# First transfers in order, and lower parts of output weights on GpSimd, in a gated cross-attention and int4 feed-forward block

## What was changed

The context, the rope table and the mask move from ScalarE's queue into SyncE's, between the first weights. Queries of group 1 are taken piece by piece, as those of group 0 were. The first rotation no longer stands behind the mask. The loads of the down scales move behind the first exponentials, and the splitting and spreading of scales begin one step later. The down weights are loaded later in the queue. GpSimd makes the lower parts of the output weights in place of VectorE, and groups 5 and 6 are made in three passes too. The output product is cut in upper and lower parts. The last three tiles of scales are spread behind the last output product, the last two of them multiplied in behind the lower parts of the second layer norm. The products with zeros, which keep TensorE busy, are fewer.

```diff
--- before.py
+++ after.py
@@ -53,13 +53,14 @@
 WO_PIECES = REP * D // PIECE
 HK = KT // 2
 QKV_SLOTS, WO_SLOTS = 9, 8
-IN_PARTS = range(1, 5)
+IN_PARTS = range(1, 7)
 V_BUFFERS = 4
 AHEAD = 3
 LO_ROW = 32
 LAG = 3
-WARM_UP = 56
-KEEP_CLOCK, KEEP_CLOCK_EARLY = 44, 12
+DOWN_BEHIND = ((), (0,), (1,), (2,), (), (3,), (4, 5, 6), ())
+WARM_UP = 52
+KEEP_CLOCK, KEEP_CLOCK_EARLY = 32, 8
 EPS = 1e-5
 STATISTICS, NORM = 2, 6
 MASKED = -1e9
@@ -123,8 +124,9 @@
         ps_s, ps_pT, ps_oT, ps_scale, ps_y = ps[:, 4, :], ps[:, 5, :], ps[:, 5, :], ps[:, 6, :], ps[:, 7, :]
         ps_last_y = (ps[:, 2, 0:D // 2], ps[:, 3, 0:D // 2])
         ps_last_pT, ps_last_oT = ps[:, 0, :], ps[:, 1, :]
-        ps_idle, ps_xT = ps[:, 4, 0:P], ps[:, 3, :].rearrange("p (k t) -> p k t", k=KT)
+        ps_last_scale = (ps[:, 5, :], ps[:, 4, :])
+        ps_idle, ps_last_idle, ps_xT = ps[:, 4, 0:P], ps[:, 7, 0:P], ps[:, 3, :].rearrange("p (k t) -> p k t", k=KT)
         ps_x1T = [ps[:, bank, 0:HK * S].rearrange("p (k t) -> p k t", k=HK) for bank in range(2)]
         ps_gate_up = [ps[:, bank, :].rearrange("p (k t) -> p k t", k=KT) for bank in (0, 1, 2, 3, 4, 5, 7)]
         ps_ffn, ps_last_ffn = ps[:, 6, :], (ps[:, 0, 0:D // 2], ps[:, 1, 0:D // 2])
@@ -176,11 +178,15 @@
 
         def turned_bank(g):
 
-            return ps_pT if g < KV - 1 else ps_last_pT
+            return ps_pT if g < KV - 2 else ps_last_pT
 
         def attended_bank(g):
 
             return ps_oT if g < KV - 1 else ps_last_oT
+        def scale_bank(t):
+            return ps_last_scale[t - FT + 2] if t >= FT - 2 else ps_scale
 
         def gate_up_bank(j, u):
 
@@ -210,9 +216,17 @@
                 sp.dma_start(down_w[:, 2 * j:2 * j + 2, :].bitcast(I32).rearrange("p t o -> p (t o)"), down_d[:, j, :]).then_inc(down_in[j], 16)
 
             sp.dma_start(x[:], x_d).then_inc(x_in, 16)
-            for g in range(AHEAD):
-                for piece in range(QKV_PIECES):
-                    load_qkv(g, piece)
+            sp.dma_start(cT[:].rearrange("p k t -> p (k t)"), ctx_d).then_inc(ctx_in, 16)
+            load_qkv(0, KEYS_VALUES)
+            load_qkv(0, QUERIES[0])
+            sp.dma_start(rope[:].rearrange("p a h -> p (a h)"), rope_d).then_inc(rope_in, 16)
+            load_qkv(0, QUERIES[1])
+            load_qkv(1, KEYS_VALUES)
+            sp.dma_start(mask[:], mask_d).then_inc(mask_in, 16)
+            for piece in QUERIES:
+                load_qkv(1, piece)
+            for piece in range(QKV_PIECES):
+                load_qkv(2, piece)
             for g in range(KV):
                 if g + AHEAD < KV:
                     for piece in range(QKV_PIECES):
@@ -221,8 +235,8 @@
                     if later < KV:
                         for piece in range(WO_PIECES):
                             load_wo(later, piece)
-                if g < PAIRS:
-                    load_down(g)
+                for j in DOWN_BEHIND[g]:
+                    load_down(j)
             for half in range(2):
                 cols = slice(half * D // 2, (half + 1) * D // 2)
                 sp.wait_ge(y_added, half + 1)
@@ -232,7 +246,6 @@
         @block.scalar
         def _(act):
             act.dma_start(ident[:], ident_d).then_inc(ident_in, 16)
-            act.dma_start(cT[:].rearrange("p k t -> p (k t)"), ctx_d).then_inc(ctx_in, 16)
 
             def standard_deviation(steps):
 
@@ -248,13 +261,14 @@
             standard_deviation(STATISTICS)
             act.wait_ge(x_turned, 1)
             nc.scalar.activation(xT[:], ps_xT, ACT.Copy).then_inc(xT_done, 1)
-            act.dma_start(rope[:].rearrange("p a h -> p (a h)"), rope_d).then_inc(rope_in, 16)
-            act.dma_start(mask[:], mask_d).then_inc(mask_in, 16)
             load_table(ACT.Exp, 1)
-            act.wait_ge(s_rows_clear, 1)
-            down_s = down_s_d.rearrange("j (t o) -> (j t) o", t=2)
-            act.dma_start(s_rows[0:FT, :], down_s).then_inc(s_hi_in, 16)
-            act.dma_start(s_rows[LO_ROW:LO_ROW + FT, :], down_s).then_inc(s_lo_in, 16)
+            def load_down_scales():
+                act.wait_ge(s_rows_clear, 1)
+                down_s = down_s_d.rearrange("j (t o) -> (j t) o", t=2)
+                act.dma_start(s_rows[0:FT, :], down_s).then_inc(s_hi_in, 16)
+                act.dma_start(s_rows[LO_ROW:LO_ROW + FT, :], down_s).then_inc(s_lo_in, 16)
 
             def copy_probs(g):
                 act.wait_ge(p_turned, g + 1)
@@ -311,6 +325,7 @@
             copy_values(0)
             copy_values(1)
             exponentials(0)
+            load_down_scales()
             copy_values(2)
             normalise_probs(0)
             copy_values(3)
@@ -333,7 +348,11 @@
                 exponentials(n - 1)
                 copy_probs(n - 2)
                 normalise_probs(n - 1)
+                if n == KV - 1:
+                    output_weights_hi(n - 1, [0])
                 copy_attended(n - 2)
+                if n == KV - 1:
+                    output_weights_hi(n - 1, [1])
                 if n == 5:
                     gate_factors()
             copy_probs(KV - 2)
@@ -431,7 +450,7 @@
 
                 dve.wait_ge(down_in[t // 2], 16)
                 dve.wait_ge(scale_spread, t + 1)
-                nc.vector.tensor_tensor(down_w[:, t, :], ps_scale, down_w[:, t, :].bitcast(I32), ALU.mult).then_inc(down_scaled, 1)
+                nc.vector.tensor_tensor(down_w[:, t, :], scale_bank(t), down_w[:, t, :].bitcast(I32), ALU.mult).then_inc(down_scaled, 1)
 
             def last_probs():
 
@@ -456,14 +475,6 @@
                 dve.wait_ge(rotated, 3 * (g + 1))
                 nc.vector.tensor_tensor(qkT[:, g % 2, :], qkT[:, g % 2, :], rope_b[:], ALU.add).then_inc(roped, 1)
 
-            def output_weights_lo(g, pieces=range(WO_PIECES)):
-                for piece in pieces:
-                    i = g * WO_PIECES + piece
-                    dve.wait_ge(wo_hi_done, parts_of(g, piece))
-                    nc.vector.tensor_tensor(wo_lo[:, g % 2, piece, :], wo_w[:, i % WO_SLOTS, :], wo_hi[:, g % 2, piece, :].bitcast(F32),
-                                            ALU.subtract).then_inc(wo_lo_done, 1)
             def attended_lo(g):
                 dve.wait_ge(oT_done, g + 1)
                 nc.vector.tensor_tensor(oT_lo[:, g % 2, :], attended_bank(g), oT_hi[:, g % 2, :].bitcast(F32), ALU.subtract).then_inc(oT_lo_done, 1)
@@ -486,10 +497,9 @@
                 nc.vector.reciprocal(inv_sum[:, g % 2, :], row_sum[:, g % 2, :]).then_inc(inv_done, 1)
 
             dve.wait_ge(rope_in, 16)
+            rotate(0)
             dve.wait_ge(mask_in, 16)
             nc.vector.tensor_scalar(allowed[:], mask[:], 0.0, None, ALU.not_equal).then_inc(allow_done, 1)
-            rotate(0)
-            split_scales()
             for n in range(1, 4):
                 if n >= 2:
                     invert_sums(n - 2)
@@ -497,23 +507,26 @@
                 mask_scores(n - 1)
                 row_maximum(n - 1)
             invert_sums(2)
-            scale_down(0)
             for n in range(4, KV):
                 attended_lo(n - 3)
-                output_weights_lo(n - 3)
                 mask_scores(n - 1)
                 row_maximum(n - 1)
-                scale_down(2 * n - 7)
+                if n == 4:
+                    split_scales()
+                else:
+                    scale_down(2 * n - 9)
                 rotate(n)
                 invert_sums(n - 1)
-                scale_down(2 * n - 6)
+                scale_down(2 * n - 8)
 
             mask_scores(KV - 1)
             row_maximum(KV - 1)
-            scale_down(FT - 5)
+            attended_lo(KV - 3)
+            scale_down(FT - 7)
             invert_sums(KV - 1)
             last_probs()
-            for t in range(FT - 4, FT - 1):
+            attended_lo(KV - 2)
+            for t in range(FT - 6, FT - 3):
                 scale_down(t)
 
             dve.wait_ge(y_done, KV - 1)
@@ -526,11 +539,13 @@
                 ordered(lambda: nc.vector.bn_stats(stats[:, half, :], x[:, cols]))
             row_statistics(1, 2)
             normalise(x1_normed, 2)
-            scale_down(FT - 1)
+            scale_down(FT - 3)
             for half in range(2):
                 tiles = slice(half * HK, (half + 1) * HK)
                 dve.wait_ge(fT_hi_done, half + 1)
                 nc.vector.tensor_tensor(fT_lo[:, tiles, :], ps_x1T[half], fT_hi[:, tiles, :], ALU.subtract).then_inc(fT_lo_done, 1)
+            scale_down(FT - 2)
+            scale_down(FT - 1)
             dve.wait_ge(gate_up_s_in, 16)
 
             def last_groups(j, u):
@@ -589,11 +604,12 @@
             nc.gpsimd.memset(eps[:], EPS).then_inc(eps_set, 1)
             nc.gpsimd.memset(scores[:], MASKED).then_inc(filled, 1)
 
-            last_wo_in = (wo_in[(KV * WO_PIECES - 1) % WO_SLOTS], 16 * (KV * WO_PIECES // WO_SLOTS))
-            for j, (done, passed) in enumerate(((kv_done, 6), (kv_done, 8), (q_done, 8)) + (last_wo_in,) * (PAIRS - 3)):
```

(118 more changed lines are left out.)

## The computation

```python
def dequant(q, s, g=128):            # q int4 values, s one scale per 128 inputs
    O, In = q.shape
    return (q.reshape(O, In // g, g) * s[:, :, None]).reshape(O, In)

def attention(query, context, mask, wq, wk, wv, wo):     # 32 query heads, 8 key/value heads of 128
    q, k = rope(heads(query @ wq)), rope(heads(context @ wk))
    v = heads(context @ wv)
    scores = einsum('bhgqd,bhkd->bhgqk', q, k) / sqrt(128)
    w = softmax(where(mask, scores, -1e9))
    return merge(einsum('bhgqk,bhkd->bhgqd', w, v)) @ wo

def ffn(x, gate_q, gate_s, up_q, up_s, down_q, down_s):  # 512 -> 1792 -> 512
    h = silu(x @ dequant(gate_q, gate_s).T) * (x @ dequant(up_q, up_s).T)
    return h @ dequant(down_q, down_s).T

# x, context (8, 128, 512) float32
x = x + tanh(g_xattn) * attention(layernorm(x), context, mask, wq, wk, wv, wo)
x = x + tanh(g_ffn) * ffn(layernorm(x), gate_q, gate_s, up_q, up_s, down_q, down_s)
```

## Baseline

| what | before |
|---|---|
| time, median of 2 runs | 137.96 us (137.55 to 138.36) |
| profiled execution: its time, its span | 137.6 us, 135.8 us |
| spans of the 8 cores | 134.4 to 135.8 us |
| TensorE busy | 127.2 us (94%) |
| VectorE busy | 89.8 us (66%) |
| ScalarE busy | 65.6 us (48%) |
| GpSimd busy | 12.7 us (9%) |
| DMA busy share from 12 to 92 us | 0.98 to 1.02 |
| TensorE's granted clock, 12 to 20 us and 20 to 28 us | 0.92 and 0.87 |

### Profiler output for the unedited kernel

The page is one execution under the profiler, slowest core; times in us unless marked ns, Lnnn a source line. Parts: engine busy times, 40 slices in busy tenths (PEclk is TensorE's granted clock), DMA queues, the critical chain, the costliest instruction groups (busy, mean ns, idle before and its releaser), DMA issues.

```text
span 135.8 us, 2604 instructions; the slowest of 8 cores (134.4 to 135.8 us)
## 1 busy us (share of the span) xinstructions
PE 127.2 (94%) x989; PEld 105.7 (78%) x989; DVE 89.8 (66%) x180; ACT 65.6 (48%) x201; POOL 12.7 (9%) x19
## 2 busy tenths in 40 slices
PE   6979859999989999999999999999999999999991
PEld 6869859999954998898899799755468898766560
DVE  3600077849494599698698698754066789986942
ACT  4060000046565965655566506373061699987600
POOL 3000000000000000010000011002300025355000
PEclk9999977999999999999999999999999999999999
DMA  3999999999999999999999999992999930000002
GB/s 113 199 335 316 311 330 338 333 335 320 327 345 341 298 286 286 286 302 273 274 333 321 319 322 299 201 206 66 145 116 138 156 71 5 0 2 5 0 0 77
DMA packets 9284, 29.64 MB, mean 218 GB/s; under 512 B 1436, under 2 KB 2076, under 8 KB 9272
## 3 DMA queue, kind: packets, MB, share of 16 engines
q1 hardware_dynamic: 7200, 25.17, 57.4%
q0 software_dynamic: 1008, 3.67, 17.9%
q10 hardware_dynamic: 1064, 0.64, 2.4%
HBM read 32.88 MB, written 0.26 MB: 244 GB/s over the span
## 4 chain that ended last, share of the span: by engine, by line
PE 64%; DVE 12%; DMA 11%; ACT 6%; issue 2%; SPq 2%; POOL 1%; ACTq 0%; DVEq 0%
PE ps L647 15%; DMA qkv_w<-in_wqkv 11%; PE ps L804 8%; PE ps L710 8%; PE ps L701 6%; PE ps L793 4%; PE ps L681 4%; DVE rope_b L452 4%; PE ps L638 3%; PE ps L636 3%; PE ps L666 3%; PE ps L768 3%; ACT probs L296 2%; PE ps L690 2%; DVE qkv_w L542 2%; PE ps L621 2%
## 5 line engine op out<-in xcount | busy, mean ns | idle before, releaser
L647 PE MATMUL ps<-xT,qkv_w 128*128 128x128 f32 x224 | 27.9, 286 | 2.2 <-DMA qkv_w<-in_wqkv 2.2
L647 PEld LDWEIGHTS ps<-xT,qkv_w 128*128 128x128 f32 x224 | 27.2, 202 | 2.3 <-issue 2.3
L296 ACT ACTIVATE probs<-scores,neg_max 128x128 f32<-128x128 f32 x32 | 12.4, 390 | 22.7 <-DVE neg_max L482 22.7
L542 DVE SCALAR_TENSOR_TENSOR qkv_w<-ps,gate_up_s,qkv_w 128x128 f32<-128x128 f32 x56 | 15.4, 341 | 3.0 <-ACT qkv_w L362 3.0
L362 ACT ACTIVATE qkv_w<-ps,gate_up_s 128x128 f32<-128x128 f32 x56 | 15.0, 390 | 2.2 <-PE ps L793 2.2
L452 DVE SCALAR_TENSOR_TENSOR rope_b<-ps,rope 64x640 f32<-64x640 f32 x16 | 13.2, 822 | 3.0 <-PE ps L647 2.6
L434 DVE TENSOR_TENSOR down_w<-ps,down_w 128x512 f32<-128x512 f32 x14 | 9.6, 684 | 6.1 <-PE ps L690 6.0
L304 ACT ACTIVATE probs<-probs,inv_sum 128x128 f32<-128x128 f32 x28 | 8.9, 390 | 9.6 <-DVE inv_sum L486 9.5
L793 PE MATMUL ps<-fT_lo,gate_up_w 128*128 128x128 f16 x112 | 13.0, 219 | 0.0
L793 PE MATMUL ps<-fT_hi,gate_up_w 128*128 128x128 f16 x112 | 13.0, 219 | 0.0
L586 POOL DMA_DIRECT2D gate_up_w<-in_gate_up_q x7 | 3.9, 562 | 90.6 <-PE ps L638 76.6
(11 more groups left out here) (76 smaller groups left out, 194.7 us busy)
## 6 DMA issues: line engine op xcount, KB each, us to landing
qkv_w<-in_wqkv SPq DMA_DIRECT2D x24, 512.0 KB, 16.3
wo_w<-in_wo SPq DMA_DIRECT2D x16, 512.0 KB, 19.5
down_w<-in_down_q SPq DMA_DIRECT2D x7, 512.0 KB, 20.6
gate_up_w<-in_gate_up_q POOLq DMA_DIRECT2D x7, 512.0 KB, 10.2
x<-in_x SPq DMA_DIRECT2D x1, 256.0 KB, 3.2
cT<-in_ctx_t ACTq DMA_DIRECT2D x1, 256.0 KB, 7.0
y_out<-x SPq DMA_DIRECT2D x2, 128.0 KB, 1.9
rope<-in_rope ACTq DMA_DIRECT2D x1, 128.0 KB, 7.5
```

Of the source, the lines that this page charges most:

```text
L296: last = nc.scalar.activation(probs[:, g % 2, h, :], scores[:, g % 2, h, :], ACT.Exp, bias=neg_max[:, g % 2, h:h + 1], accum_out=row_sum[: ...
L542: last = nc.vector.scalar_tensor_tensor(part, gate_up_bank(j, u)[:, 2 + k, :], gate_up_s[:, 2 * j + tile, r, 2 + k:3 + k], part, ALU.mult, ...
L647: last = nc.tensor.matmul(ps_kq[g % 2][:, (h + 1) * S:(h + 2) * S], queries_of(g, h, kt), xT[:, kt, :], start=(kt == 0), stop=(kt == KT - 1))
```

## Forecast, written ahead of the run

TensorE was taken to bound the kernel from about 39 us on, transfers and the VectorE and ScalarE chain before that. Terms 3 + 0.5 + 0.7 = 4.2 us took 137.96 to about 133.8 us, range 131.8 to 136.4.

## On the chip

Run time stayed within half a per cent, up by 0.5%.

The kernel became a little slower: 138.52 us median of 40 runs, beside 138.04 us of the kernel before in 39 runs. The ratio is 1.005, with a 95% interval of 1.0032 to 1.0067. The prediction had been 133.8 us.

What follows compares the result with a forecast made beforehand.

Steps and rivals of the forecast that it cites:

- GpSimd keeps up: Output weights: GpSimd needs about 2.5 us for a lower part, 5 us for a group, and a group lasts 10.8 us.
- slowed rotations: Strongest way to the other side: GpSimd's parts slow VectorE's rotations, six groups each wait 0.7 us or more; about 139 us.
- The start: Queries of group 1 by piece 2.7 us, earlier last piece about 1 us, less the scale loads: net about 3 us.
- the mask: Start: VectorE's first rotation waited for it until 17.61 us and no longer does; part of the about 1 us added.
- The scale loads on ScalarE: Start: two loads behind the first exponentials, an issue taking 0.86 us, delay the copy of values the next rotation needs.
- The middle: Two spreads of scales leave busy TensorE, 0.5 us; groups 5 and 6 in three passes, 0.7 us remaining of 1.4 us.
- The three passes of an output product: Groups 5 and 6 take 2.76 us in place of 3.44 us each, 1.4 us together.
- two spreads: Two spreads of scales at 0.24 us move from busy TensorE to the idle stretch after the last output products: 0.5 us.
- ScalarE's extra upper parts: Two more of 1.05 us each between the last attention steps, ahead of the last exponentials; half of 1.4 us lost as waiting.
- The feed-forward stage: Moves as a whole, its two later scalings filling a 1.28 us gap on VectorE; nothing gained or lost.

## Looking back

### Why the prediction was wrong

The forecast was 133.8 us and faster with a chance of 0.76; measured were 138.52 us against 138.04 us, a ratio of 1.005 (1.0032 to 1.0067). The step that failed is the one on GpSimd and the moved splitting. GpSimd's new work was judged only by whether it keeps up, and both its effect on VectorE and the new place of the splitting stood in the sum at nothing. The runs showed a loss of 3.2 us there.

**The main cause.** The change moved the splitting of the down scales, four short VectorE operations, from 21 us to 47 us, into the very step in which GpSimd now makes four lower parts of the output weights on end. Three of them then lasted until GpSimd's running part was through: 1.40, 2.49 and 2.34 us in place of 0.42, 0.41 and 0.15 us. The rotation of group 4 and the scales came late, TensorE waited 1.80 us for the scales, and it fell back by 3.2 us or more on every core (3.15 us at its second spread of scales on the slowest). With only the splitting moved to an idle stretch of VectorE ahead of GpSimd's first part, the kernel took 134.88 us (ratio 0.979, 0.972 to 0.986), 3.6 us less than the change as made. With the splitting left in place and the lower parts of groups 1 to 4 returned to VectorE, it took 134.15 us (ratio 0.975, 0.964 to 0.986), and the same four operations had their old durations. Either undoing is enough, so it is the meeting that costs, not the place of the splitting by itself and not that GpSimd's parts come late.

The Trainium skill has the rule in "SBUF — State Buffer", section "Who interferes with whom": VectorE shares a pair of ports with GpSimd. An instruction of VectorE with two inputs in SBUF contends with a GpSimd instruction that reads SBUF, and one in a two-port mode, which a cast can take, contends with GpSimd too; the later one waits for the whole of the other. The traces agree on which operations are hit: the casts and the operations with both inputs in SBUF stretched to about the end of a GpSimd part or beyond it, while beside such parts those that read attended values, scores or keys from PSUM kept 0.69, 0.75 and 0.82 us. In which mode the casts ran, no run here shows.

**"GpSimd keeps up" was right and was not the question.** The forecast compared 5 us for two parts with the 10.8 us of a group, and a part did take 2.4 us. With the lower parts of groups 1 to 4 moved to GpSimd and nothing else, on the kernel before, 138.16 us was measured once, beside 137.89 to 138.04 us, and the stretch from the second rotation to the last output products kept its 75.7 us on all eight cores. What was missing is a list of the VectorE operations that would run beside GpSimd, and the look at what else the diff had put into that step. The forecast named slowed rotations as the way to the other side, with 139 us. The time came out near that, but by luck: the loss fell on the splitting, which no term of the sum mentioned, in one step and not in six.

**The start: 3 us forecast.** With the start alone on the kernel before, the second rotation began 3.3 us earlier on the median core (20.3 us in place of 23.6 us). The size held, the reasons did not. The forecast took half of the 5.43 us that the queries of group 1 lasted, to be run while their second piece was under way. But 5.43 us was one core at the low clock; the other seven took 3.81 us, and after the change they still run on end in 3.7 to 3.8 us. What went was TensorE's wait for these weights (0.2 to 2.3 us by core, none with the start alone) and, on seven cores, a second rotation that stood behind the mask, the first rotation and the splitting on VectorE. The forecast named the mask; that moving the splitting away helps the start was not in it. The scale loads on ScalarE, charged with about 0.7 us, cost nothing (6.69 us from the second rotation to the third, 6.68 us before). In the changed kernel the slowest core won only 1.65 us. It idled 1.64 us before its first weights landed, was granted 0.50 of full speed, and spent 2.05 us on products that take 1.13 us at full clock. Sixteen products with zeros in that gap, added to the kernel with the splitting moved, brought 134.88 us down to 133.49 us. The forecast had not asked what the new order of transfers, with a shorter warm-up, does to the gap before the first product.

**The middle: 0.5 and 0.7 us forecast.** The three passes of an output product took 2.76 us as forecast, and two spreads left the path. With the splitting moved and the start filled, the stretch from the second rotation to the last output products took 74.8 us on every core, against 75.7 us before: 0.9 us won in place of 1.2 us. The missing part lies in a second meeting of the same kind: the last scaling of probabilities took 1.67 us in place of 0.69 us beside GpSimd's last part, and TensorE waited 0.77 us. ScalarE's extra upper parts were named for this loss and were the smaller share: 0.45 us of waiting for ScalarE. With the last part given to VectorE the scaling took 0.69 us again and the stretch fell to 74.0 to 74.4 us on five cores, but the time stayed at 133.91 us, as down weights that landed late held up the other three. The feed-forward stage, from the first of the last output products to the end, takes 35.7 to 36.0 us before and 35.7 us after: nothing was gained or lost there, as forecast.

**The sum.** Without the meeting of the splitting with GpSimd's parts, and with the gap at the start filled, the kernel took 133.49 us, close to the forecast of 133.8 us. In part that is luck: the start's 3 us came from one core's low-clock duration less a charge that did not fall due. What failed is that the diff's moves were costed one by one and not against each other.

### What to carry to other kernels

Before giving GpSimd a long elementwise job, list what VectorE does during it. Casts and operations with two inputs in SBUF were each stretched to about the end of a running GpSimd instruction or beyond it, however short they are (0.15 us became 2.34 us), while operations with one input in PSUM kept their times here; put the former in another stretch, or where idle time can absorb them. When a diff moves several things, lay the new order of both engines side by side in time, and look at the gap before the first product on every core, since the slowest one is timed.

### What the runs showed of the hardware that was not expected

GpSimd with parts on end did not shut VectorE out until its work was done: VectorE came in between two parts, once per part, so that three short operations in a row cost one part each (the ends lie 2.52 and 2.27 us apart). GpSimd itself was hardly slowed, 9.75 us for the four parts against 9.38 us when fewer of VectorE's operations met them.

The low clock after an idle stretch struck single cores. At the same place and in the same execution of the changed kernel, core 0 was granted 0.50 after 1.64 us of idling, while cores 1 and 2, with waits of 1.82 and 1.41 us, kept 1.00. With the gap filled, all eight kept at least 0.999 on average in the profiled execution, and 31 of 32 did over four executions. Nor is it bound to the start: all eight cores waited 1.80 or 1.81 us for the scales in the changed kernel, and core 4 was then granted 0.66 over the next 5 us, where two products of probabilities and values took 1.78 us, beside 1.02 us on the slowest core.
